# A recommender kernel on TensorE: one 512-column dense matmul per unit, and four transposes in a row

### Which function is being tuned?

```python
E = emb_tables[:, X, :]                     # 26 tables, 26 fields, 16 values
A = jnp.transpose(E, (1, 0, 2, 3))          # (batch, 26, 26, 16)
fm2 = jnp.einsum('bijd,ij->b', A * jnp.swapaxes(A, 1, 2), mask)[:, None]
dnn = A.reshape(B, 10816)
dnn = dnn + relu(X_dense @ dense_W.T + dense_b)
h = relu(bn(dnn @ W1.T + b1, g1, beta1))    # 10816 -> 256
h = relu(bn(h @ W2.T + b2, g2, beta2))      # 256 -> 128
out = sigmoid(fm1 + fm2 + h @ Wout.T + bout)
```

### What does the change do?

A unit's dense product becomes one matmul of 512 columns instead of two of 256. In a step it now stands between the second and the third layer-1 matmul, and the four transposes stand in a row between the third and the fourth; the step begins with layer 1. What each instruction waits for and signals is unchanged.

```diff
-            def dense_product(j, half):
+            def dense_product(j):
 ...
-                n = HB // 2
-                cols = slice(half * n, (half + 1) * n)
-                at = g * HB + half * n
-                ins = nc.tensor.matmul(xps[j % NPS][0:w, cols], dense[0:SPLIT_K, kt * P:kt * P + w],
-                                       xd[0:SPLIT_K, at:at + n], start=(half == 0), stop=(half == 1),
-                                       skip_group_check=True)
-                if half == 1:
-                    ins.then_inc(d_done, 1)
+                nc.tensor.matmul(xps[j % NPS][0:w, :], dense[0:SPLIT_K, kt * P:kt * P + w],
+                                 xd[0:SPLIT_K, g * HB:(g + 1) * HB], start=True, stop=True,
+                                 skip_group_check=True).then_inc(d_done, 1)
 ...
                 u, v = j + D_AHEAD, j + T_AHEAD
                 turns = 0 <= v < NU
+                if j >= 0:
+                    layer1(j, 0, 2)
+                if u < NU:
+                    dense_product(u)
+                if j >= 0:
+                    layer1(j, 2, 3)
                 if turns:
-                    transpose(v, 0)
-                if u < NU:
-                    dense_product(u, 0)
-                if turns:
-                    transpose(v, 1)
-                if u < NU:
-                    dense_product(u, 1)
-                if turns:
-                    transpose(v, 2)
-                if j >= 0:
-                    layer1(j, 0, 1)
-                if turns:
-                    transpose(v, 3)
+                    for q in range(HALF):
+                        transpose(v, q)
                 if j >= 0:
-                    layer1(j, 1, 6)
+                    layer1(j, 3, 6)
```

More of the change, by code:

```diff
@@ L622, in stay_warm @@
                     nc.tensor.matmul(spare[:], xd[0:SPLIT_K, 0:P], xd[0:SPLIT_K, 0:HB], start=True, stop=True)
-            def dense_product(j, half):
+            def dense_product(j):
                 kt, g = UNITS[j]
                 w = width(kt)
[L630 to L639, removed]
-                n = HB // 2
-                cols = slice(half * n, (half + 1) * n)
-                at = g * HB + half * n
-                ins = nc.tensor.matmul(xps[j % NPS][0:w, cols], dense[0:SPLIT_K, kt * P:kt * P + w],
-                                       xd[0:SPLIT_K, at:at + n], start=(half == 0), stop=(half == 1),
-                                       skip_group_check=True)
-                if half == 1:
-                    ins.then_inc(d_done, 1)
+                if j in SPLIT_WAITS:
+                    pe.wait_ge(split_done, SPLIT_WAITS[j])
+                if kt >= D_FIRST // P and j % (2 * D_PIECE // P) == 0:
+                    pe.wait_ge(dense_in, 16 * PARTS * (kt // (D_PIECE // P)))
+                if j >= NPS:
+                    pe.wait_ge(lo_done, j - NPS + 1)
+                nc.tensor.matmul(xps[j % NPS][0:w, :], dense[0:SPLIT_K, kt * P:kt * P + w],
+                                 xd[0:SPLIT_K, g * HB:(g + 1) * HB], start=True, stop=True,
+                                 skip_group_check=True).then_inc(d_done, 1)
             def rows_of(tile, t):
```

### What does the profiler show before the change?

One profiled execution on the slowest core, in us unless ns is written; L12 is line 12 of the kernel. 1 busy time (PEld: TensorE's weight loads), 2 busy tenths in 40 slices (PEclk: granted clock), 3 DMA queues, 4 the chain that ended last, 5 costly groups with the idle time before them and its releaser, 6 DMA issues.

```text
span 387.9 us, 6679 instructions
## 1 busy us (share of the span) xinstructions
PE 369.6 (95%) x2106; PEld 297.6 (77%) x2106; DVE 230.0 (59%) x860; ACT 271.0 (70%) x532; POOL 211.8 (55%) x241
## 2 busy tenths in 40 slices
PE   0688999999999999999999999999999999999996
PEld 0466888888888888888888888888888888888754
DVE  3745454455454555556556656676766777677573
ACT  2986888777878777786777676677767666665423
POOL 5787777777565736757376657366663744000000
PEclk9999999999999999999999999999999999999999
DMA  7877977777565736746465666377565669000000
GB/s 213 263 234 230 308 201 216 194 187 228 176 174 168 204 83 203 213 135 190 137 189 156 179 193 181 83 220 195 154 166 165 147 156 167 5 1 3 0 0 2
DMA packets 22553, 61.23 MB, mean 158 GB/s; under 512 B 4816, under 2 KB 5198, under 8 KB 22520
## 3 DMA queue, kind: packets, MB, share of 16 engines
q0 software_dynamic: 13312, 44.42, 42.3%
q1 hardware_dynamic: 8796, 15.33, 12.9%
q10 hardware_dynamic: 412, 1.07, 1.0%
HBM read 59.98 MB, written 0.83 MB: 157 GB/s over the span
## 4 chain that ended last, share of the span: by engine, by line
PE 88%; ACT 3%; DMA 3%; DVE 2%; POOL 2%; issue 1%; DVEq 0%; ACTq 0%
PE acc L688 59%; PE xps L668 19%; PE xps L643 9%; POOL gath L315 2%; DMA wraw<-w1t 1%; DMA gath<-table,idx 1%; PE xps L730 1%; DVE stats L588 1%; DMA kept<-xs 1%; ACT xps L392 1%; PE xps L739 1%; ACT xhi L401 0%; ACT kept L344 0%; DVE xlo L526 0%; DVE dense L474 0%
## 5 line engine op out<-in xcount | busy, mean ns | idle before, releaser
L315 POOL DMA_INDIRECT gath<-table,idx x208 | 204.9, 985 | 70.5 <-issue 59.1
L526 DVE TENSOR_TENSOR xlo<-xps,xhi 128x512 fp32r<-128x512 f32 (+1 forms) x170 | 117.5, 691 | 141.7 <-ACT xhi L401 141.4
L392 ACT ACTIVATE xps<-xps 128x512 f32<-128x512 f32 (+1 forms) x170 | 99.3, 584 | 89.4 <-PE xps L643 88.5
L668 PE MATMUL xps<-ident,gath 128*128 128x128 f32 x624 | 156.4, 276 | 0.6 <-ACT xps L392 0.6
L688 PE MATMUL acc<-xhi,whi 128*128 128x512 f32 (+1 forms) x340 | 149.1, 438 | 0.0
L688 PE MATMUL acc<-xlo,whi 128*128 128x512 f32 (+1 forms) x340 | 147.9, 435 | 0.0
L688 PE MATMUL acc<-xhi,wlo 128*128 128x512 f32 (+1 forms) x340 | 134.5, 396 | 0.0
L401 ACT CAST xhi<-xps 128x512 fp32r<-128x512 f32 (+1 forms) x170 | 100.8, 593 | 2.4 <-PE xps L668 2.3
L643 PE MATMUL xps<-xd,dense 126*128 126x256 bf16 (+1 forms) x340 | 86.1, 278 | 14.5 <-DVE xd L465 12.0
L668 PEld LDWEIGHTS xps<-ident,gath 128*128 128x128 f32 x624 | 88.9, 143 | 13.2 <-issue 1.5
L688 PEld LDWEIGHTS acc<-xlo,whi 128*128 128x128 f32 (+1 forms) x340 | 64.3, 189 | 19.5 <-issue 0.2
(11 more groups left out here) (60 smaller groups left out, 109.8 us busy)
## 6 DMA issues: line engine op xcount, KB each, us to landing
wraw<-w1t SPq DMA_DIRECT2D x43, 256.0 KB, 3.9
gath<-table,idx POOLq DMA_INDIRECT x208, 3.9
dense<-parts SPq DMA_DIRECT2D x27, 84.0 KB
parts<-dense SPq DMA_DIRECT2D x1, 803.9 KB, 5.2
dense<-d ACTq DMA_DIRECT2D x1, 535.9 KB, 5.2
kept<-d ACTq DMA_DIRECT2D x1, 504.0 KB
kept<-x SPq DMA_DIRECT2D x1, 504.0 KB
dense<-parts SPq DMA_DIRECT2D x3, 47.9 KB
```

Of the source, the lines that this page charges most:

```text
L315: nc.gpsimd.indirect_dma_start(gath[:, f % NA, t, :], None, table, bass.IndirectOffsetOnAxis(ap=idx[:, f, t:t + 1], axis=0)).then_inc(gath ...
L392: nc.scalar.activation(xps[u % NPS][0:w, :], xps[u % NPS][0:w, :], ACT.Relu).then_inc(relu_done, 1)
L526: nc.vector.tensor_tensor(xlo[0:w, u % NXT, :], xps[u % NPS][0:w, :], xhi[0:w, u % NXT, :].bitcast(f32), ALU.subtract).then_inc(lo_done, 1)
L668: ins = nc.tensor.matmul(xps[j % NPS][0:w, q * P:(q + 1) * P], rows_of(TILES[kt], g * HALF + q), ident[:], start=False, stop=(q == HALF - ...
```

### How fast was the old version?

| | before |
|---|---|
| time, median of 3 | 389.49 us (388.43 to 390.11) |
| profiled execution: its own time / its span | 389.65 us / 387.9 us |
| PE busy | 369.6 us, 95% of the span |
| PEld busy | 297.6 us, 77% |
| ACT busy | 271.0 us, 70% |
| DVE busy | 230.0 us, 59% |
| share of the chain that ended last: PE | 88% |
| of it layer-1 matmuls (L688) / transposes (L668) / dense products (L643) | 59% / 19% / 9% |
| PE busy between 40 and 350 us | all of it, at a granted clock of 1.00 |

### What did the forecast say?

The prediction took TensorE's start-to-start matmul distances to bound the kernel: at best -1.7 us over 170 units, eaten by about 1.5 us of waits in crowded steps, giving 389.6 us, likely between 387.3 and 393.5 us.

### Did it help?

The edit hardly moved the run time (+0.42%).

| | before | after |
|---|---|---|
| median of 15 executions each | 389.37 us (388.43 to 391.12) | 390.99 us (390.19 to 393.0) |
| ratio to before, 95% interval | | 1.0042 (1.0027 to 1.0058) |
| profiled execution: its own time / its span | 389.65 / 387.9 us | 391.12 / 389.3 us |
| PE instructions (matmuls) | 2106 | 1936 |
| PEld busy | 297.6 us | 270.9 us |

The change makes the kernel 1.6 us, 0.4%, slower. TensorE has 170 matmuls fewer, is still busy all of the time between 40 and 350 us, and yet gets through its steps more slowly.

A forecast was written before the change was run, and what follows sets the result against it.

The forecast's parts named there:

- the sum: Over 170 units: 170 x (0.23 - 0.24) = -1.7 us at best, zero with rounding; against it waits of about 1.5 us.
- no change over 0.5%: Whole kernel: time within 0.5% of before, chance 0.52; faster by over 0.5% had 0.22, slower 0.26.
- TensorE bounds the steady steps: TensorE, 40 to 350 us: no idle time, steps repeat every 2.06 us, so distances between matmul starts count.
- Transposes in a row cost no more than mixed ones: Four transposes of a step: 0.11 us from one to the next, as between dense matmuls; weight loads cost nothing.
- The single dense matmul has 512 columns, as layer 1's have, so I take 0.23 us, as good as the 0.24 it replaces.: Dense product of each step: one matmul at 0.23 us replaces two of 0.12 us each, 0.24 us together.
- Late `xlo`: Layer 1's wait in few crowded steps: spare time cut from 1.3 to 0.8 us, 0.1 to 0.3 us each, about 1.5 us.

### Why the time stayed in the range, and where the sum failed

The kernel took 390.99 us against 389.37 us before, ratio 1.0042 (1.0027 to 1.0058); the prediction was 389.6 us, between 387.3 and 393.5 us, with no change over 0.5% as the likeliest case. The time is in the range, by luck in part: two of the prediction's four steps missed, and their errors had opposite signs.

A step is what TensorE does for one of the 170 units: a dense product, four transposes and six layer-1 matmuls. Its length is an average over 150 steps of the trace.

- **TensorE bounds the steady steps, and start-to-start distances are what adds up.** Held: it is busy throughout from 40 to 350 us before and after, and a step went from 2.0597 to 2.0669 us.
- **Transposes in a row cost no more than mixed ones.** Held: 0.11 us each, with 128-column weights too. With the dense product behind the first of them and the other three in a row the step was even shorter than before, 2.0497 us.
- **"The single dense matmul has 512 columns, as layer 1's have, so I take 0.23 us, as good as the 0.24 it replaces."** This term of the sum failed, in both of its numbers. The 0.24 us was what remained of a rounded step; averaged over 150 steps the two halves take 2 x 112 = 224 ns. And the single matmul has no one price: 219 ns among transposes, but some 232 ns where the change put it (dense product and following layer-1 matmul take 463.6 ns together, of which a layer-1 matmul alone takes some 232 ns). The prediction asked what the matmul costs, and not what stands on either side of it.
- **Late `xlo` (VectorE's result, which the first layer-1 matmul of a unit waits for) would cost about 1.5 us in a few crowded steps.** Failed: in none of the 150 steps did the layer-1 matmul wait for it. The prediction had 1.3 us to spare in one crowded step and expected 0.8 us after the change; it measured 0.80 us, and that was enough there. The closest step had 0.18 us left. With the dense product moved among the transposes that same step did come up short, by 0.2 us, the only one of 150. Before 36 us, where the prediction looked for nothing, the listed waits for `xlo` grew from 2.5 to 5.2 us. The total came near the truth only because the loss expected here stood in for the loss in the dense product's place and at the start.

**The main cause** of the measured loss is the place of the dense product between two layer-1 matmuls. Merging the halves alone, in the old order, made the kernel faster: 387.97 us against 389.95 us, ratio 0.9948 (0.9931 to 0.9965), step 2.0501 us. Moving the dense product between layer-1 matmuls, with the transposes in a row, cost 17 ns of each step (2.0669 us), 2.9 us over 170 units, more than the merge gave. With the dense product alone moved from there to behind the first transpose, and everything else as changed, the step fell to 2.0497 us and the kernel took 388.24 us against 390.07 us, ratio 0.9962 (0.9945 to 0.9979). Moved only one matmul further, behind a layer-1 matmul but ahead of the transposes, it gave 2.0571 us: so 7 ns go with the layer-1 matmul ahead, and 10 ns with having one behind as well.

The 7 ns go with a late weight load. In the changed kernel the dense product's load stood idle 0.27 us and started with its own matmul; with a transpose ahead it started one matmul earlier, and its idle time fell from 37.0 to 12.5 us in the stretch from 60 to 340 us. The wait for `lo_done` in front of it is not the reason: taken away, it left the idle time at 37.0 us and the step at 2.0665 us. The Trainium skill, in "TensorE: Matmul & The Clock Gate", section "Step-by-step: what each phase is for", says that the next tile's weights load while the running tile's matmul streams; the traces agree for the loads of transposes and layer-1 matmuls in the steady steps, and for a dense product behind a transpose, and differ for a dense product behind a layer-1 matmul. That the late load causes the 7 ns is not shown, only that the two come and go together. Why this load is held back, and what the 10 ns are, no run here settles: only about half of the 10 can be found in the dense product and the layer-1 matmul behind it, the rest lies in other layer-1 matmuls. That weights (bf16 against f32) or the kind of matmul decide it is a guess.

The rest of the sum: 7.2 ns x 170 = 1.2 us for the steps; 0.4 us gained at the end, where in two steps the dense product's weights are 64 columns wide and now have two neighbours and not four; and the remaining 0.8 us arises at the start, where the trace of the changed kernel is 0.68 us behind when the seventh unit (unit 6) is done. With the old order in the first steps alone the kernel took 390.32 us, ratio 1.0010 (0.9995 to 1.0025), about 1.2 us less than the changed kernel over its own runs of before. Two kernels with the dense product in two halves in the new place, the first steps in the old order in one and in the new order in the other, took 391.06 and 392.12 us. The start moves by up to two microseconds between profiled executions, so this share is read from the times, and its mechanism was not shown.

### What carries over to other kernels?

On this saturated TensorE the price of a matmul depended on its neighbours: take it from a place with the same neighbours, look whether its weight load starts one matmul ahead, and try a bf16 matmul beside the transposes before putting it between rounded-f32 matmuls. Measure a loop by the distance of the same instruction over 100 steps or more, since 7 ns a step is invisible in one step and made 1.2 of the 1.6 us here. When a change does two things, time each alone: here one was worth 2.0 us and the other cost more than that. And count how many steps an expected loss has, with the time to spare in each: here none of the 150 was short.

### What did the runs show of the hardware?

- Two matmuls of 256 columns took 224 ns, one of 512 took 219 ns, among transposes. The Trainium skill, in "TensorE: Matmul & The Clock Gate", section "Wait — 56ns, not 53.3ns?", gives N / 2.4 GHz + about 2.5 ns from start to start; by that an estimate is 218 ns for the two and 216 ns for the one. The traces agree in the direction, with 3 to 6 ns more. The layer-1 matmuls of this kernel, also of 512 columns, are 228 to 235 ns apart on average, by their place in the step; there the measured distance stands, not the formula.
- The same dense product took 227 ns behind a layer-1 matmul with a transpose behind it. Between two layer-1 matmuls it and the one behind it took 463.6 ns together, some 232 ns for itself, and there it made hardly a difference whether it was one matmul or two (2.0669 against 2.0683 us a step).
- A dense product (bf16) with weights of 64 columns cost about 0.1 us of distance on either side (0.20 to 0.26 us from start to start against 0.11 us beside transposes before the change). Transposes (f32) with weights of 64 columns did not: from one step to the next 367.03 - 365.21 = 1.82 us, no more than the 2.0597 us of a full step less the 0.224 us of its two dense halves.
